# Feed-forward and expert stages on 14 tiles of 128 tokens in place of 16 tiles of 112

**Profile.** One profiled execution on the slowest core, in us unless ns is written; L12 is line 12 of the kernel. 1 busy time (PEld: TensorE's weight loads), 2 busy tenths in 40 slices (PEclk: granted clock), 3 DMA queues, 4 the chain that ended last, 5 costly groups with the idle time before them and its releaser, 6 DMA issues.

```text
span 888.0 us, 36779 instructions
## 1 busy us (share of the span) xinstructions
PE 850.6 (96%) x16188; PEld 629.5 (71%) x16188; DVE 649.7 (73%) x1383; ACT 590.2 (66%) x984; POOL 582.2 (66%) x878
## 2 busy tenths in 40 slices
PE   4899999999999999999998998999999999999997
PEld 3567767677776777677776455877787878788876
DVE  6556666676675766666667687798898988897775
ACT  3555665667655676666665686767677767777775
POOL 7647756757557566575679377789987878786100
PEclk9899999999999999999999998999999999999999
DMA  8111122121221211212101100001101010000000
GB/s 303 35 38 49 62 73 68 42 73 39 73 73 38 73 52 59 73 44 68 38 4 56 42 2 1 1 3 49 49 2 49 7 44 2 1 1 1 13 11 22
DMA packets 10359, 38.44 MB, mean 43 GB/s; under 512 B 1112, under 2 KB 4824, under 8 KB 9184
## 3 DMA queue, kind: packets, MB, share of 16 engines
q1 hardware_dynamic: 9776, 35.39, 11.8%
q10 hardware_dynamic: 432, 0.81, 0.3%
HBM read 35.28 MB, written 0.92 MB: 41 GB/s over the span
## 4 chain that ended last, share of the span: by engine, by line
PE 74%; DVE 12%; POOL 8%; ACT 2%; issue 2%; DMA 1%; POOLq 0%; DVEq 0%; ACTq 0%
PE psum L1291 62%; PE psum L1398 7%; DVE part_max L950 4%; PE psum L1375 3%; DVE q_region L1189 2%; POOL z_grp L554 2%; POOL q_region L478 1%; POOL w_raw L477 1%; POOL e_scale L547 1%; DVE neg L957 1%; DVE y_tm L1209 1%; DMA x_tm<-in_x 1%; DVE neg_max L955 1%; ACT q_region L848 1%; DVE stats L911 1%
## 5 line engine op out<-in xcount | busy, mean ns | idle before, releaser
L950 DVE TENSOR_REDUCE part_max<-psum 112x2 f32<-112x1000 f32 x192 | 230.4, 1200 | 132.2 <-PE psum L1291 132.2
L1189 DVE TENSOR_TENSOR q_region<-q_region 128x448 f16<-128x448 f32 x256 | 173.0, 712 | 40.6 <-ACT q_region L843 39.2
L848 ACT ACTIVATE q_region<-psum,b_fold 128x448 f32<-128x448 f32 x256 | 157.0, 639 | 62.9 <-PE psum L1291 58.5
L422 POOL TENSOR_TENSOR q_region<-q_region,ones 128x500 f16<-128x500 f32 x96 | 97.8, 1019 | 145.8 <-ACT q_region L661 145.8
L728 ACT ACTIVATE q_region<-psum 125x1792 f32<-125x1792 f32 x96 | 159.6, 1663 | 47.9 <-PE psum L1291 47.9
L1291 PE MATMUL psum<-q_region 128*112 128x128 f16 (+2 forms) x1920 | 168.3, 246 | 0.0
L1291 PEld LDWEIGHTS psum<-q_region 128*112 128x112 f16 (+1 forms) x1920 | 128.3, 124 | 31.5 <-POOL q_region L478 0.8
L843 ACT CAST q_region<-q_region 128x448 f16<-128x448 f32 x256 | 139.3, 575 | 0.0
L1291 PEld LDWEIGHTS psum<-q,q_region 32*125 32x125 f32 x3072 | 106.0, 185 | 0.2
L1291 PE MATMUL psum<-q,q_region 32*125 32x112 f32 x3072 | 105.3, 269 | 0.0
L1398 PE MATMUL psum<-q_region 125*32 125x56 f32 x6144 | 102.8, 215 | 1.3 <-issue 1.3
(11 more groups left out here) (185 smaller groups left out, 1624.4 us busy)
## 6 DMA issues: line engine op xcount, KB each, us to landing
t<-in_ctx_t SPq DMA_DIRECT2D x32, 750.0 KB, 4.4
w_raw<-in_w SPq DMA_DIRECT2D x8, 1024.0 KB, 5.6
x_tm<-in_x SPq DMA_DIRECT2D x4, 224.0 KB, 6.6
out<-x_tm SPq DMA_DIRECT2D x4, 224.0 KB, 2.5
squares_s<-in_squares ACTq DMA_DIRECT2D x1, 576.0 KB, 4.9
dense_s<-in_dense SPq DMA_DIRECT2D x1, 512.0 KB, 10.9
rows_s<-in_rows ACTq DMA_DIRECT2D x1, 201.0 KB, 7.5
b_raw<-in_b SPq DMA_DIRECT2D x8, 2.0 KB
```

Of the source, the lines that this page charges most:

```text
L422: T(k16[par][:, keys], k32[par][:, keys], ones32[:, 0:1].to_broadcast([P, KW]), mul).then_inc(k16_done, 1)
L848: nc.scalar.activation(h32[par][:, q, :], bank[q][:, 0:CW], ACT.Gelu, scale=1.0 / WS, bias=b1_fold[l % 2][:, k:k + 1]).then_inc(gelu_done, 1)
L950: V.tensor_reduce(out=part_max[0:PAIR, st:st + 2, r], in_=psum[0:PAIR, 5:7, 0:KW], axis=AX.X, op=ALU.max).then_inc(max_read, 1)
L1189: V.tensor_tensor(h_lo[par][:, q, :], h32[par][:, q, :], h_hi[par][:, q, :], sub).then_inc(hlo_done, 1)
```

**Old kernel.**

| what | value |
|---|---|
| time, median of 3 | 886.83 us (886.21 to 890.31) |
| the profiled execution, its time | 889.77 us |
| its span | 888.0 us |
| mean granted TensorE clock | 0.989 of full speed |
| TensorE busy (matmuls) | 850.6 us, 96% of the span |
| TensorE busy (weight loads) | 629.5 us, 71% |
| VectorE busy | 649.7 us, 73% |
| ScalarE busy | 590.2 us, 66% |
| GpSimd busy | 582.2 us, 66% |

**Reference program.**

```python
# x: (32, 56, 128), 1792 tokens in all; ctx: (32, 1500, 128)
x = x + tanh(g_xattn) * xattn(layernorm(x), ctx)    # attention, then a feed-forward part
x = x + tanh(g_ffn) * ffn(layernorm(x))             # 4 expert layers

# end of xattn
ff = relu(x @ lin1_w.T + lin1_b) @ lin2_w.T + lin2_b         # 128 -> 512 -> 128
return _ln(x + ff, ln3_g, ln3_b)

# one of the 4 layers of ffn, 4 experts, each applied to every token
logits = einsum('bsh,he->bse', x, rw) + rb
vals, idx = top_k(softmax(logits), 2);  vals = vals / vals.sum(-1)
xhat = layernorm(x)
xe = xhat[None] * g[:, None, None, :] + b[:, None, None, :]
h = gelu(einsum('ebsh,ehf->ebsf', xe, w1) + b1)              # 128 -> 512
y = einsum('ebsf,efh->ebsh', h, w2) + b2                     # 512 -> 128
x = sum over experts of comb[e] * (x + y[e])                 # comb: vals at the two chosen experts
```

**Modification.** In the feed-forward part and in the expert layers the tokens lie in 14 tiles of 128, in groups of 4, 3, 3 and 4 tiles (512, 384, 384 and 512 tokens). The attention keeps its tiles of 112. As the residual `x_tm` now has another layout than the attention's, x is loaded a second time, once the input norm has read it, and the adding of the bias to it comes four batch rows later. The buffers that share `q_region` are laid out anew, and the work on the next layer's b1 moves in TensorE's order. The loop over groups 2 and 3 of the layers 1 to 3 is written out.

```diff
+NT = (4, 3, 3, 4)
+T0 = (0, 4, 7, 10, 14)
+GW = max(NT) * P
...
+        def late_tiles(c):
+            return slice(T0[c], T0[c + 1])
+        def late_cols(c):
+            return slice(T0[c] * P, T0[c + 1] * P)
...
+            sp.wait_ge(normed[LN_IN], CHUNKS)
+            sp.dma_start(x_tm[:, 0:T0[-1], :], x.rearrange("(t p) c -> p t c", p=P)).then_inc(x_again, 16)
             def load_t(b, par):
...
-                    if b < 2:
-                        residual_bias(b)
+                    if 4 <= b < 6:
+                        residual_bias(b - 4)
...
# GpSimd, normalise_e
-                for i in range(CT):
-                    last = TS(z_grp[a, i, :], src(i), e_scale[a, i:i + 1], e_shift[a, i:i + 1], mul, add)
+                for i in range(n):
+                    last = TS(z_grp[:, i, :], src(i), e_scale[:, i:i + 1], e_shift[:, i:i + 1], mul, add)
...
# ScalarE, unit (n = NT[g] * P)
-                    nc.scalar.activation(h32[par][:, q, :], bank[q][:, 0:CW], ACT.Gelu, scale=1.0 / WS,
+                    nc.scalar.activation(h32[par][:, q, 0:n], bank[q][:, 0:n], ACT.Gelu, scale=1.0 / WS,
...
# VectorE, low_parts and accumulate
-                    V.tensor_tensor(h_lo[par][:, q, :], h32[par][:, q, :], h_hi[par][:, q, :], sub).then_inc(hlo_done, 1)
+                    V.tensor_tensor(h_lo[par][:, q, 0:n], h32[par][:, q, 0:n], h_hi[par][:, q, 0:n], sub).then_inc(hlo_done, 1)
...
-                for i in range(CT):
+                for i in range(NT[g]):
...
# TensorE, dense_rows
-                    pe.wait_ge(x2_tr_evac, c + 1)
+                    pe.wait_ge(x2_tr_evac, (2, 2, 3, 4)[c])
...
# TensorE, hidden and output
-                    dst, w = bank[q][:, 0:CW], slice(e * FF + q * P, e * FF + (q + 1) * P)
+                    dst, w = bank[q][:, 0:NT[g] * P], slice(e * FF + q * P, e * FF + (q + 1) * P)
                     mm(dst, w1_hi[s][:, w], xt_hi[:, toks], True, False)
...
-                for i in range(CT):
-                    dst, toks = bank[4 + par][0:TP, i * P:(i + 1) * P], slice(i * TP, (i + 1) * TP)
-                    mm(dst, ones_h[:, :], b2_parts[l][:, e * P:(e + 1) * P], True, False)
+                for i in range(NT[g]):
+                    dst, toks = bank[4 + par][:, i * P:(i + 1) * P], slice(i * P, (i + 1) * P)
+                    mm(dst, ones_w[:, :], b2_parts[l][:, e * P:(e + 1) * P], True, False)
                     for q in range(FT):
                         w = slice((e * FT + q) * P, (e * FT + q + 1) * P)
                         mm(dst, h_hi[par][:, q, toks], w2_hi[s][:, w], False, False)
...
-            expert_groups(pe, group)
+            for l in range(LAYERS):
+                for g in range(CHUNKS):
+                    group(l, g)
```

More of the change, by code:

```diff
@@ L137, in flamingo_block, with late_part, by_q @@
         w2_raw = sb("w2_raw", [P, EXPERTS * FT, P])
-        def region(chunk, words, dt=f32, at=0):
-            v = q_region[:, chunk * CB * QW + at:chunk * CB * QW + at + words]
+        EW, HW = EXPERTS * FF // 2, FT * GW
+        def late_part(at, words, dt=f32):
+            v = q_region[:, at:at + words]
             return v if dt is f32 else v.bitcast(dt)
[L144 to L155, removed]
+        def by_q(v):
+            return v.rearrange("p (q n) -> p q n", q=FT)
+        XT, LO, H32 = HW, HW + TOK, 2 * HW + TOK
+        WT = H32 + 2 * HW
+        ffh = [by_q(late_part(at, FT * NT[c] * P)) for c, at in enumerate((LO, 0, WT, WT + FT * NT[2] * P))]
+        xt_hi, xt_lo = late_part(XT, TOK // 2, f16), late_part(XT + TOK // 2, TOK // 2, f16)
+        h32 = [by_q(late_part(H32 + i * HW, HW)) for i in range(2)]
+        h_hi = [by_q(late_part(i * HW // 2, HW // 2, f16)) for i in range(2)]
+        h_lo = [by_q(late_part(LO + i * HW // 2, HW // 2, f16)) for i in range(2)]
+        w1_hi = [sb("w1_hi0", [P, 2 * EW], f16), late_part(WT, EW, f16)]
+        w1_lo = [sb("w1_lo0", [P, 2 * EW], f16), late_part(WT + EW, EW, f16)]
+        w2_hi = [sb("w2_hi0", [P, 2 * EW], f16), late_part(WT + 2 * EW, EW, f16)]
+        w2_lo = [sb("w2_lo0", [P, 2 * EW], f16), late_part(WT + 3 * EW, EW, f16)]
         y_grp, z_grp = (sb(n, [P, CT, P]) for n in ("y_grp", "z_grp"))
@@ L227, in chunk, with norm_tiles @@
             return slice(CT * c, CT * (c + 1)) if is_int(c) else bass.ds(c * CT, CT)
+        def late_tiles(c):
+            return slice(T0[c], T0[c + 1])
+        def late_cols(c):
+            return slice(T0[c] * P, T0[c + 1] * P)
+        def norm_tiles(k, c):
+            if k in (LN_THREE, LN_OUTER):
+                return slice(0, P), late_tiles(c), NT[c]
+            return slice(0, TP), slice(CT * c, CT * (c + 1)), CT
         def tiles_of(bank_i):
@@ L235, in units_before @@
             return g * EXPERTS + (CHUNKS * EXPERTS * l + e)
[L237 to L246, removed]
         def chained(engine, s, base):
@@ L261, in router_terms @@
             slot = m % 4
-            return e_stds[0:TP, slot, :], lg_biases[0:TP, slot, :, :]
+            n = NT[m % CHUNKS]
+            return e_stds[:, slot, 0:n], lg_biases[:, slot, 0:n, :]
         def routed(m):
-            return lg_two[:, m % 2], best_two[:, m % 2], second_two[:, m % 2]
+            n = NT[m % CHUNKS]
+            return lg_two[:, m % 2, 0:n], best_two[:, m % 2, 0:n], second_two[:, m % 2, 0:n]
         def follower(l, g):
@@ L398, in scale @@
             def scale(k, c):
-                at = LN_SLOT[k], slice(CT * c, CT * (c + 1))
+                rows, tiles, n = norm_tiles(k, c)
+                at = rows, LN_SLOT[k], tiles
                 pool.wait_ge(var_ready[k], c + 1)
-                step(T(ln_scale[0:TP, *at], ln_var[0:TP, *at], neghalf[0:TP, :], ALU.pow))
-                T(ln_shift[0:TP, *at], ln_neg[0:TP, *at], ln_scale[0:TP, *at], mul).then_inc(scale_ready[k], 1)
+                step(T(ln_scale[*at], ln_var[*at], neghalf[rows, 0:n], ALU.pow))
+                T(ln_shift[*at], ln_neg[*at], ln_scale[*at], mul).then_inc(scale_ready[k], 1)
             def t_high(b, par):
@@ L562, in gaps @@
                 lg, best, second = routed(m)
-                a = slice(0, TP)
+                a = slice(0, P), slice(0, NT[m % CHUNKS])
                 pool.wait_ge(rank_ready, m + 1)
[L565 to L569, removed]
+                T(picked[a], best, second, add)
+                link(T(best, best, second, sub))
+                link(T(halves[a], best, lg, mul))
+                link(T(halves[*a, 0:2], halves[*a, 0:2], halves[*a, 2:4], add))
+                T(gap[a], halves[*a, 0], halves[*a, 1], add).then_inc(gap_ready, 1)
             def weigh_experts(m, g):
@@ L645, in normalise @@
                 act.wait_ge(scale_ready[k], c + 1)
-                for i in range(CT):
-                    t = CT * c + i
-                    last = nc.scalar.activation(dst[0:TP, t, :], src(t, i), ACT.Identity, bias=ln_shift[0:TP, LN_SLOT[k], t:t + 1],
-                                                scale=ln_scale[0:TP, LN_SLOT[k], t:t + 1])
+                rows, tiles, n = norm_tiles(k, c)
+                for i in range(n):
+                    t = tiles.start + i
+                    last = nc.scalar.activation(dst[rows, t, :], src(t, i), ACT.Identity, bias=ln_shift[rows, LN_SLOT[k], t:t + 1],
+                                                scale=ln_scale[rows, LN_SLOT[k], t:t + 1])
                 last.then_inc(normed[k], 1)
@@ L908, in variances @@
             def variances(k, c, src):
-                for i in range(CT):
-                    last = V.bn_stats(stats[0:TP, i, :], src(CT * c + i, i))
+                rows, tiles, n = norm_tiles(k, c)
+                for i in range(n):
+                    last = V.bn_stats(stats[rows, i, :], src(tiles.start + i, i))
                 step(last)
-                for i in range(CT):
-                    last = V.bn_aggr(mv[0:TP, i, :], stats[0:TP, i, :])
+                for i in range(n):
+                    last = V.bn_aggr(mv[rows, i, :], stats[rows, i, :])
                 step(last)
-                at = LN_SLOT[k], slice(CT * c, CT * (c + 1))
-                V.tensor_scalar(ln_neg[0:TP, *at], mv[0:TP, :, 0], -1.0, None, mul)
-                V.tensor_scalar(ln_var[0:TP, *at], mv[0:TP, :, 1], EPS, None, add).then_inc(var_ready[k], 1)
+                at = rows, LN_SLOT[k], tiles
+                V.tensor_scalar(ln_neg[*at], mv[rows, 0:n, 0], -1.0, None, mul)
+                V.tensor_scalar(ln_var[*at], mv[rows, 0:n, 1], EPS, None, add).then_inc(var_ready[k], 1)
             def input_statistics(c):
@@ L1032, in invert_sums, with to_residual @@
                 V.reciprocal(inverse[:, :], sums[:, :]).then_inc(inv_ready, 1)
-            def to_residual(c, bank_i, bias, s):
-                V.scalar_tensor_tensor(out=f_t[:, c * CW:(c + 1) * CW], in0=bank[bank_i][:, 0:CW], scalar=bias[:, 0:1],
-                                       in1=f_t[:, c * CW:(c + 1) * CW], op0=add, op1=add).then_inc(s, 1)
```

(87 more changed lines are left out.)

83 lines of the change are left out of this document (42 added, 41 removed).

**Forecast.** The prediction took TensorE to set the time in the expert layers. It summed 3*5.8 - 3 + 2 + 1 - 1 = 16.4 us less, giving 870.5 us, range 862 to 879.

**Outcome.** Change in run time: -2.9%.

The kernel after takes 862.12 us (median of 4 runs, 859.31 to 863.23), the kernel before 888.47 us beside it (4 runs). The ratio is 0.971, 95% interval 0.9687 to 0.9734: 26 us less. The profiled execution took 861.4 us, its span is 859.6 us, 28.4 us shorter than the span of before.

What follows compares the result with a forecast made beforehand.

Steps and rivals of the forecast that it cites:

- output blocks: Expert layers, output part on TensorE: 56 blocks a layer for 64, at 0.72 us each, 5.8 us less a layer.
- router logits: Expert layers on TensorE: transposes and logits together give a further 1 us less in all.
- layer 0: First expert layer: held by other things, such as GpSimd's splitting of weights, so it gains 2 us in place of 5.8.
- the new waits: Groups of 3 tiles: VectorE needs as much time as TensorE, costing 1 us in each of layers 1 to 3.
- the second load of x: Start of the kernel: it stands ahead of the context loads and may cost 1 us.
- The rival that would have made the kernel slower: Short groups: each of 64 units waits 0.5 us longer for its residual, 32 us against 24 saved, 895 us; slower 0.03.

**Why the prediction was right about the direction and too small in the size.**

The prediction said faster, 870.5 us, with a range from 862 to 879; the kernel takes 862.12 us. The main cause of the gain is the one that it named: TensorE runs 56 output blocks in a layer and not 64 (a block is one tile's 13 matmuls that move the columns of w2). With the 8 blocks a layer put back and all else left the time rose from 862.1 to 876.1 us, 14 of the 26 us. But 26 us came where 16.4 were added up, and that the time lies inside the range, by 0.1 us and with runs from 859.3 to 863.2, is luck. Five terms were off, all to the same side: router logits by 3.0 us, layer 0 by 3.1, the new waits by 1.4, the second load of x by 1, and the feed-forward part, which had no term, by about 1.

- **Output blocks: right in layers 1 to 3.** TensorE moves the 128 columns of w2 once for each tile and matmul, so 14 tiles need 56 blocks of 13 matmuls in a layer and 16 tiles need 64, at 0.72 us each, 5.8 us a layer. By spans, layers 1 to 3 took back 16.9 us with the blocks put back (1.8 of them a single wait for a residual), where 24 blocks are worth 17.4. The block itself didn't get faster: with only its weight loads widened from 112 to 128 columns the old kernel took 886.7 us (887.3 without), at 0.72 us a block as ever. The Trainium skill, page "TensorE: Matmul & The Clock Gate", section "Wait — 56ns, not 53.3ns?", gives 55.6 ns from start to start at 128 moved columns on the full clock; 0.72 us over 13 is 55 ns, which agrees.
- **Router logits: the step that missed.** The prediction gave transposes and logits 1 us in all. A logits stretch fell from 0.60 us to 0.30 us (4 tiles) or 0.23 us (3 tiles), 1.3 us in each of the layers 1 to 3. Fewer tiles are the small part of it. A logit matmul moves only 4 columns, and its pace went from 52 to 25 ns when its weight load had 128 columns and not 112. The old kernel with three of four tiles loaded wide, and nothing else changed, took 883.5 us, 3.8 us less. The row was there before the change: the matmuls of 4 columns stood 52 ns apart, where those of 128 columns stood 55 ns apart, and so weren't bound by what they moved. The Trainium skill, same page, section "Weight-path perf modes — Fast Weight Load (FWL) and DoubleRow", says that the fast weight load is on when there are exactly 128 weights and the type isn't FP32, and measured about twice the speed. The pace agrees, 25 ns against 52; one load's record goes only from 130 to 98 ns.
- **Layer 0: right that it hides blocks, wrong that little would come.** The prediction gave it 2 us; it gave 5.1 us (98.7 to 93.6). Its reason, that other things than TensorE's work hold the layer, is shown: with 8 more blocks it took 92.1 us, no longer than without. Its reading of where, GpSimd with the splitting of the next layer's weights, fits the last two thirds of the layer: there TensorE lost 8.4 us of work, waited 7.8 us more and gained 0.6 us, and GpSimd worked for 20 us with hardly a pause ahead of the last wait, 7.4 of them on the splitting. What it missed lies earlier. Up to the transposes of the second group the kernel gained 1.5 us; the old one waited there 1.5 us for the tokens that GpSimd normalises, the new one didn't. From there to the transposes of the third group it took 14.5 us in all four kernels with 16 tiles and 10.7 to 11.7 us in all four with 14; the wait for GpSimd at the end went from 2.91 to 0.36 us. The trace of the old kernel shows GpSimd held up twice while VectorE ran four residuals in a row, so that its chain took 10.5 us; in the kernel with groups of 3, 3, 4 and 4 tiles, also four in the third group, it took 7.4 us. Two explanations by the order of the groups were tried and fell: with 3, 4, 3, 4 tiles layer 0 took 95.0 us, with 3, 3, 4, 4 tiles 92.1 us. That these 3 us are two engines' timing rather than work is what the rows suggest; it wasn't isolated.
- **New waits in the short groups: fewer than forecast.** 1 us was taken off for each of the layers 1 to 3. TensorE's idle time rose there by 0.4, 0.7 and 0.5 us, 1.6 us in all. VectorE went to 0.90 of layer 2 and not 0.94: it had been at 0.88 of it, and it gave up 4.1 us and not only the 2.7 us of its accumulations.
- **The second load of x: 1 us was taken off, none is seen.** The load stands ahead of the context loads at 29.4 us, and the first softmax exponent came at 49.9 us, as in an execution of the old layout (49.8 us). The feed-forward part, left out of the sum, gave about 1 us.

Written out with the measured terms, layers 1 to 3 have 17.4 (blocks) + 4.0 (logits) - 1.6 (waits) = 19.8 us, and the spans show 19.5 us. The rival that would have made the kernel slower, 0.5 us of waits in each of a layer's 16 units of group and expert, would be 8 us a layer; layer 2 has 0.86 us of idle time in all.

**What to carry to other kernels.**

With 128 columns moved, a matmul with data as its weights costs the same whether 112 or 128 columns of weights are in use (0.72 us a block either way): filling the tiles to 128 rows removes whole blocks, and the gain is the number of blocks times the pace of their starts, wherever TensorE is the limit. Take the price of short matmuls from the distance of their starts, and where it stays above what their columns account for, look at the width of their weight load: f16 loads of 128 columns ran at twice the pace of loads of 112. In a stage that waits on a chain of other engines, such as the first of a pipeline, expect neither the full saving nor none; cut the stage at the waits, read the chain that ends each, and ask what the new sizes do to its collisions.

**What the runs showed of the hardware that was not expected.**

A load of 112 f16 columns of weights can be followed by the next after 52 ns, one of 128 columns after 25 ns; behind 128 moved columns (55 ns) the difference vanishes.

A GpSimd operation of normally 0.2 us lasted 2.32 us, the length of four VectorE residuals in a row (2.23 us), not of one; it did so in all four kernels with 16 tiles. In the 14-tile kernels single GpSimd operations got through between two residuals, at 0.40 to 0.70 us each. The Trainium skill, page "SBUF — State Buffer", section "🔬 SBUF: two separate sides", says that VectorE with two inputs in SBUF and a GpSimd operation that reads SBUF take turns on a shared port pair, and that the later one blocks until the other has finished; the traces agree with the blocking, and show that it can last through four instructions. Which one is held differs: by the records the operation that was held for the whole run had started 0.02 to 0.04 us ahead of VectorE's first residual (540.22 against 540.24), and those that got through began with it or up to 0.16 us behind it. Records of GpSimd are rough, and the timing wasn't varied by itself, so what decides it stays open.

TensorE's clock was seen to fall after idle time, though not each time. In layer 0 of the old kernel it was busy for 2.09 of 5 us, and then the granted clock was 0.50 (1.2 GHz) for the next 5 us, with work at hand (length; busy of PE, PEld, DVE, ACT, POOL; clock; DMA share, GB/s):

```profile
545.00:550.00 5.00, 2.09 (x29) 1.92 (x27) 4.79 (x18) 0.83 (x2) 4.74 (x10) 0.83 0.00 0
550.00:555.00 5.00, 5.00 (x19) 2.41 (x17) 1.06 (x5) 3.56 (x9) 2.67 (x11) 0.50 0.01 3
```

The kernel after has 3.08 and 2.58 us busy in the same two stretches and a clock of 1.00 in both; its own clock fell in layer 0 later, to 0.50 from 598.0 to 601.4 us. The clock doesn't explain the shorter layer 0: from the transposes of the third group to those of the fourth, where the old kernel's 6.8 us at 0.50 lie, both kernels take 14.3 us. The drop at 33 us came in some executions and not in others of the same code up to there. Where it lasted 6.8 us, in two profiled executions, the first exponent came at 52.4 and 52.3 us, in the others at 48.5 to 51.4 us.
